# Splitting eight blocks of expert weights during the first attention

### Which function is being tuned?

```python
x = x + _L0_xattn_ref(_layernorm(x), ctx_1024, ctx_1024, ...)    # 16 heads of 16
x = x + _L0_ffn_ref(_layernorm(x), Wg, bg, W1, b1, W2, b2)       # 8 experts, 2 for each sequence
x = x + _L1_xattn_ref(ctx_1024, ctx_1024, _layernorm(x), mask, ...)
x = x + _L1_ffn_ref(_layernorm(x), W_fc, W_proj)

# _L0_ffn_ref
gate_logits = jnp.einsum('bsd,de->bse', x, Wg) + bg
top_vals, top_idx = jax.lax.top_k(gate_logits, TOP_K)
for i in range(TOP_K):
    e = top_idx[..., i].reshape(-1)[:batch]
    h = gelu(jnp.einsum('bsd,bdh->bsh', x, W1[e]) + b1[e][:, None, :])
    y = jnp.einsum('bsh,bhd->bsd', h, W2[e]) + b2[e][:, None, :]
    out = out + gate_scores[..., i:i + 1] * y
```

### Which lines change?

Eight blocks, the first 128 rows of each expert's W1, are loaded and split while the first attention runs: one in every fifth step, ScalarE at the end of its step, VectorE at the end of its. Their halves stand in two buffers of 16 KB per partition that live through the whole kernel; in the masked attention the same bytes hold the eight stacks qS and kS. The raw blocks go through four places in place of nine, and after the eighth split four more raw blocks are loaded there. The order of the blocks changes: the eight W1 blocks first, then W2, W1, W2 of each expert. The preparation has 24 blocks to split, of which 4 are loaded, and again thirteen places.

```diff
-AHEAD = 9
+AHEAD, SPLIT_AHEAD = 4, 8
...
-        qS = four("qS", [P, QB, PAIR * S], F16)
-        kS = four("kS", [P, QB, PAIR * S], F16)
+        if first:
+            qS, kS = (four(n, [P, QB, PAIR * S], F16) for n in ("qS", "kS"))
+        else:
+            qS, kS = ([t[:, 2 * i:2 * i + 2, :].rearrange("p e n -> p (e n)").rearrange("p (b n) -> p b n", b=QB)
+                       for i in range(4)] for t in halves)
...
+        def ahead_of(u, count):
+            n, at = divmod(u.no - 3, 5)
+            return n if n in range(count) and not at else None
...
+                    if first:
+                        n = ahead_of(u, SPLIT_AHEAD + AHEAD)
+                        if n is not None:
+                            split_ahead.load(sp, n)
+                        return
...
-                    if n not in range(len(raw_ahead) if first else 4) or at:
-                        return
-                    if first:
-                        raw, sem = raw_ahead[n]
-                        src = expert_sources(io)[n]
-                        sp.dma_start(raw_view(raw, src), src).then_inc(sem, 16)
-                    else:
+                    if n in range(4) and not at:
...
+                def high_ahead(u):
+                    n = ahead_of(u, SPLIT_AHEAD)
+                    if n is not None:
+                        split_ahead.high(act, n)
...
-                             (7, norm1)]
+                             (7, norm1), (4, high_ahead)]
...
+                def low_ahead(u):
+                    n = ahead_of(u, SPLIT_AHEAD)
+                    if n is not None:
+                        split_ahead.low(v, n)
...
-                             (1, lo_c), (8, norm1_stats)]
+                             (1, lo_c), (8, norm1_stats), (6, low_ahead)]
...
-    out = []
-    for e in range(EXP):
-        for i in range(2):
-            at = slice(i * KB // 2, (i + 1) * KB // 2)
-            out.append(io["L0_ffn_W1"][e].rearrange("(b p) n -> p b n", p=P)[:, at, :])
-            at = slice(i * HB // 2, (i + 1) * HB // 2)
-            out.append(io["L0_ffn_W2"][e].rearrange("(b p) n -> p b n", p=P)[:, at, :])
-    return out
+    def w1(e, i):
+        return io["L0_ffn_W1"][e].rearrange("(b p) n -> p b n", p=P)[:, i:i + 1, :]
+    def w2(e, i):
+        return io["L0_ffn_W2"][e].rearrange("(b p) n -> p b n", p=P)[:, i * HB // 2:(i + 1) * HB // 2, :]
+    rest = [block for e in range(EXP) for block in (w2(e, 0), w1(e, 1), w2(e, 1))]
+    return [w1(e, 0) for e in range(EXP)] + rest
...
-def expert_buffers(k, n_seq):
-    return {"w1_hi": k.sb("w1_hi", [P, EXP, KB, HID], F16), "w1_lo": k.sb("w1_lo", [P, EXP, KB, HID], F16),
+class SplitAhead:
+    def __init__(self, io, raw, halves, s_ld, s_hi, s_lo):
+        self.sources, self.raw, self.halves = expert_sources(io), raw, halves
+        self.s_ld, self.s_hi, self.s_lo = s_ld, s_hi, s_lo
+    def view(self, n):
+        return raw_view(self.raw[n % AHEAD], self.sources[n])
+    def load(self, sp, n):
+        if n >= AHEAD:
+            sp.wait_ge(self.s_lo, n - AHEAD + 1)
+        sp.dma_start(self.view(n), self.sources[n]).then_inc(self.s_ld[n % AHEAD], 16)
+    def high(self, act, n):
+        act.wait_ge(self.s_ld[n % AHEAD], 16 * (n // AHEAD + 1))
+        act.activation(self.halves[0][:, n:n + 1, :], self.view(n), ACT.Copy, scale=p2(W_X)).then_inc(self.s_hi, 1)
+    def low(self, v, n):
+        v.wait_ge(self.s_hi, n + 1)
+        v.scalar_tensor_tensor(out=self.halves[1][:, n:n + 1, :], in0=self.view(n), scalar=p2(W_X),
+                               in1=self.halves[0][:, n:n + 1, :], op0=ALU.mult, op1=ALU.subtract).then_inc(self.s_lo, 1)
+def expert_buffers(k, n_seq, halves):
+    more = [k.sb(f"w1_{x}", [P, EXP, HID], F16) for x in ("hi", "lo")]
+    return {"w1_hi": [halves[0], more[0]], "w1_lo": [halves[1], more[1]],
...
-def prepare_experts(kk, c, w, late, io, idx_d, first_raw, s_first):
-    EARLY, LAST = 9, 6
+def prepare_experts(kk, c, w, late, io, idx_d, split_ahead, spare):
+    EARLY, LAST = 14, 6
...
-    jobs = []
+    jobs = [(w["w1_hi"][0][:, e:e + 1, :], w["w1_lo"][0][:, e:e + 1, :]) for e in range(EXP)]
...
-        for i in range(2):
-            at = slice(i * KB // 2, (i + 1) * KB // 2)
-            jobs.append((w["w1_hi"][:, e, at, :], w["w1_lo"][:, e, at, :]))
-            at = slice(i * HB // 2, (i + 1) * HB // 2)
-            jobs.append((w["w2"][:, e, at, 0, :], w["w2"][:, e, at, 1, :]))
+        lower, upper = (w["w2"][:, e, i * HB // 2:(i + 1) * HB // 2, :, :] for i in range(2))
+        jobs += [(lower[:, :, 0, :], lower[:, :, 1, :]), (w["w1_hi"][1][:, e:e + 1, :], w["w1_lo"][1][:, e:e + 1, :]),
+                 (upper[:, :, 0, :], upper[:, :, 1, :])]
+    done = SPLIT_AHEAD
...
-    raw = first_raw + [t[:, :] for t in more]
+    raw = split_ahead.raw + [spare[:, i * HID:(i + 1) * HID] for i in range(5)] + [t[:, :] for t in more]
...
-    s_ld = s_first + [kk.sem(f"expert_ld{i}") for i in range(len(more))]
-    s_hi, s_lo, s_b, s_t, s_i = (kk.sem(f"expert_{x}") for x in ("hi", "lo", "b", "t", "i"))
+    s_ld = split_ahead.s_ld + [kk.sem(f"expert_ld{i}") for i in range(slots - AHEAD)]
+    s_hi, s_lo = split_ahead.s_hi, split_ahead.s_lo
+    s_b, s_t, s_i = (kk.sem(f"expert_{x}") for x in ("b", "t", "i"))
+    def slot(i):
+        return (i - done) % slots
...
-        return raw_view(raw[i % slots], sources[i])
+        return raw_view(raw[slot(i)], sources[i])
+    def loaded(i):
+        before = done // AHEAD if slot(i) < AHEAD else 0
+        return 16 * ((i - done) // slots + 1 + before)
...
-        for i in range(len(first_raw), slots):
-            sp.dma_start(view(i), sources[i]).then_inc(s_ld[i], 16)
+        for i in range(done + AHEAD, done + slots):
+            sp.dma_start(view(i), sources[i]).then_inc(s_ld[slot(i)], 16)
...
-        for i in range(slots, len(jobs)):
+        for i in range(done + slots, len(jobs)):
...
-            sp.dma_start(view(i), sources[i]).then_inc(s_ld[i % slots], 16)
+            sp.dma_start(view(i), sources[i]).then_inc(s_ld[slot(i)], 16)
...
-            act.wait_ge(s_ld[i % slots], 16 * (i // slots + 1))
+            act.wait_ge(s_ld[slot(i)], loaded(i))
...
-        low(v, range(EARLY))
+        low(v, range(done, EARLY))
...
-    return ({"sync": sync, "tensor": tensor, "scalar": lambda act: high(act, range(len(jobs) - LAST)), "vector": vector},
+    return ({"sync": sync, "tensor": tensor, "scalar": lambda act: high(act, range(done, len(jobs) - LAST)), "vector": vector},
...
-                                                 w["w1_hi"][:, bass.ds(e, 1), kb, cols].rearrange("p o n -> p (o n)"),
-                                                 w["w1_lo"][:, bass.ds(e, 1), kb, cols].rearrange("p o n -> p (o n)"),
+                                                 w["w1_hi"][kb][:, bass.ds(e, 1), cols].rearrange("p o n -> p (o n)"),
+                                                 w["w1_lo"][kb][:, bass.ds(e, 1), cols].rearrange("p o n -> p (o n)"),
...
-        first_raw = [region[:, i * HID:(i + 1) * HID] for i in range(AHEAD)]
-        s_first = [k.sem(f"first_raw{i}") for i in range(AHEAD)]
+        halves = [k.sb(f"w1_first_{x}", [P, EXP, HID], F16) for x in ("hi", "lo")]
+        split_ahead = SplitAhead(io, [region[:, i * HID:(i + 1) * HID] for i in range(AHEAD)], halves,
+                                 [k.sem(f"first_raw{i}") for i in range(AHEAD)], k.sem("expert_hi"), k.sem("expert_lo"))
...
-            attention(nc, k1, c, w, io, n_seq, True, list(zip(first_raw, s_first)))
+            attention(nc, k1, c, w, io, n_seq, True, split_ahead=split_ahead)
...
-            w = expert_buffers(k2, n_seq)
+            w = expert_buffers(k2, n_seq, halves)
+            spare = k2.sb("spare", [P, 5 * HID], F32)
...
-                most, rest = prepare_experts(kk, c, w, w_late, io, idx_d, first_raw, s_first)
+                most, rest = prepare_experts(kk, c, w, w_late, io, idx_d, split_ahead, spare)
...
-            experts(nc, k2, c, w, w_late, io, n_seq, region[:, 4 * HID:AHEAD * HID])
+            experts(nc, k2, c, w, w_late, io, n_seq, spare)
...
-            attention(nc, k3, c, w_late, io, n_seq, False, then=lambda k, *shared: spiking(k, w_late, io, n_seq, *shared))
+            attention(nc, k3, c, w_late, io, n_seq, False, halves=halves, then=lambda k, *shared: spiking(k, w_late, io, n_seq, *shared))
```

More of the change, by code:

```diff
@@ L478, in v4, with attention @@
     return t.rearrange("p (b n) -> p b n", b=KB)
-def attention(nc, k0, c, w, io, n_seq, first, raw_ahead=(), then=None):
+def attention(nc, k0, c, w, io, n_seq, first, split_ahead=None, halves=None, then=None):
     units = n_seq // PAIR
```

### Where does the old version spend its time?

How to read it: one execution, slowest core, us unless ns; L and a number is a source line. 1 busy time by engine, 2 the same in 40 slices (tenths; PEclk the granted TensorE clock), 3 DMA queues, 4 the chain that set the end, 5 groups by cost and what they waited for, 6 DMA issues and landing times. The chain is left out here.

```text
span 3888.0 us, 134428 instructions
## 1 busy us (share of the span) xinstructions
PE 3699.7 (95%) x47408; PEld 2875.9 (74%) x47408; DVE 3091.1 (80%) x5266; ACT 2208.8 (57%) x4529; POOL 2208.9 (57%) x3316
## 2 busy tenths in 40 slices
PE   5999999994899999999999996899999989999999
PEld 4777777772677777777777775566666658888888
DVE  4888888886777777777777775799889877777777
ACT  3777777775444444444444442577767764555554
POOL 5666666663354533333333334366656667887777
PEclk9999999997899999999999998899999999999999
DMA  4677777765333322222222223699999962333332
GB/s 123 187 210 206 211 213 219 215 201 160 99 81 80 81 66 74 65 74 65 67 71 65 74 62 87 157 211 212 219 209 209 213 151 80 79 75 76 79 75 72
DMA packets 834241, 502.59 MB, mean 129 GB/s; under 512 B 262037, under 2 KB 824408, under 8 KB 833480
## 3 DMA queue, kind: packets, MB, share of 16 engines
q1 hardware_dynamic: 832680, 493.49, 50.3%
q0 software_dynamic: 928, 0.49, 0.1%
HBM read 251.27 MB, written 214.96 MB: 120 GB/s over the span
## 5 line engine op out<-in xcount | busy, mean ns | idle before, releaser
L1506 ACT ACTIVATE all_region<-phase_loop_hid,phase_b1T 128x128 f32<-128x128 f32 x2048 | 586.1, 368 | 728.0 <-PE phase_loop_hid L193 693.5
L191 PE MATMUL phase_loop_hid<-phase_loop_moe_h,phase_w_hi 128*128 128x128 f16 x4096 | 728.1, 220 | 0.1
L193 PE MATMUL phase_loop_hid<-phase_loop_moe_h,phase_w_lo 128*128 128x128 f16 x4096 | 726.4, 219 | 0.0
L192 PE MATMUL phase_loop_hid<-phase_loop_moe_h,phase_w_hi 128*128 128x128 f16 x4096 | 726.4, 219 | 0.0
L1112 DVE TENSOR_REDUCE phase_loop_mx<-phase_loop_score 128x8 f32<-128x1024 f32 x512 | 625.8, 1222 | 100.6 <-PE phase_loop_score L875 94.8
L1472 PE MATMUL phase_loop_moe_y<-phase_w,all_region 128*128 x2048 | 693.6, 379 | 0.3
L1030 ACT ACTIVATE phase_loop_pt<-phase_loop_scoreT 128x1024 f32<-128x1024 f32 x448 | 458.6, 1024 | 271.5 <-PE phase_loop_scoreT L909 269.2
L1474 PE MATMUL phase_loop_moe_y<-phase_w,all_region 128*128 x2048 | 558.2, 273 | 0.0
L1524 DVE TENSOR_SCALAR all_region<-all_region 128x512 f16<-128x512 f32 x512 | 257.6, 503 | 248.6 <-PE phase_loop_moe_y L1474 192.8
L191 PEld LDWEIGHTS phase_loop_hid<-phase_loop_moe_h,phase_w_hi 128*128 x4096 | 400.6, 98 | 66.5 <-issue 0.4
L1527 DVE SCALAR_TENSOR_TENSOR all_region<-all_region 128x512 f16<-128x512 f32 x512 | 410.1, 801 | 17.6
(11 more groups left out here) (276 smaller groups left out, 9846.6 us busy)
## 6 DMA issues: line engine op xcount, KB each, us to landing
qk_scratch<-phase_loop_qk SPq DMA_DIRECT2D x192, 256.0 KB, 3.5
phase_loop_qS<-qk_scratch SPq DMA_DIRECT2D x768, 64.0 KB, 3.2
phase_loop_cin<-in_ctx SPq DMA_DIRECT2D x128, 256.0 KB, 4.6
x_scratch<-phase_loop_x SPq DMA_DIRECT2D x128, 256.0 KB, 3.1
h_scratch<-phase_loop_hr SPq DMA_DIRECT2D x128, 256.0 KB, 3.8
phase_loop_kS<-qk_scratch SPq DMA_DIRECT2D x384, 64.0 KB, 2.4
ks_scratch<-ct_scratch SPq DMA_DIRECT2D x384, 64.0 KB, 2.4
phase_loop_kS<-ks_scratch SPq DMA_DIRECT2D x128, 192.0 KB, 3.9
```

The source lines that it names most:

```text
L191: eng.matmul(out, l_hi, r_hi, start=start, stop=False)
L192: eng.matmul(out, l_hi, r_lo, start=False, stop=False)
L193: return eng.matmul(out, l_lo, r_hi, start=False, stop=stop)
L1506: i = act.activation(hf[n % NF][:, j, :], hid(u, n)[:, j * S:(j + 1) * S], ACT.Gelu, bias=w["b1"][:, bass.ds(e * HB + (4 * half + j), 1)], ...
```

### How long did it take before?

| what | value |
|---|---|
| time, median of 3 runs | 3884.21 us |
| profiled execution: its time / its span | 3889.76 us / 3888.0 us |
| busy share of the span, PE / DVE / ACT / POOL | 95% / 80% / 57% / 57% |
| first attention | from the start to about 925 us |
| preparation of the experts: first and last split on DVE | 938.97 us to 984.6 us |
| granted clock of PE over the profiled run | 0.979 of full speed |

### What did the forecast say?

The prediction took TensorE to bound the first attention and loads the preparation after its ninth block. Its sum was 3884.2 - 3.9 (preparation) + 3 (splits) + 1 (further loads), or 3884 us, range 3877 to 3892.

### Faster or slower?

Change in run time: -0.23%.

The changed kernel takes 3877.39 us (median of 19 runs, 3869.16 to 3883.96) against 3885.19 us for the kernel before (19 runs, 3879.55 to 3892.11). The ratio is 0.9977, with a 95% interval of 0.997 to 0.9983: faster by about 9 us of 3885, with 7 to 12 in the interval. The profiled execution of the changed kernel lies near the short end of its range (3871.73 us) and that of the kernel before near the long end of its own (3889.76 us), so the 18 us between them overstate the difference.

| stage | before | after |
|---|---|---|
| start to the first load issued in the preparation | 937.9 | 943.5 |
| from there to the experts' first load | 47.0 | 43.9 |
| from there to the experts' last addition (start of VectorE's last statistics) | 1409.2 | 1392.0 |
| from there to the end | 1494.0 | 1490.5 |

The account below looks back on a forecast made before the run.

Parts of the forecast that it names:

- 3.9 us gained in the preparation: Stage splitting the expert weights: it should end 3.9 us earlier, with 20 blocks still to load instead of 23.
- 4 lost in the first attention: First attention: 3 us of TensorE's time for eight splits and 1 us for further loads.
- do the same work in other places: Experts and masked attention: same work in other places, with no term for them in the sum.
- three fewer W1 loads of 1.29 us: Preparation: three fewer W1 blocks to load, 1.29 us each, end the stage 3.9 us earlier.
- eight fewer splits: Preparation: eight splits fewer at about 1.14 us on VectorE would seem to give 9 us; rejected for 3.9.
- the loads and not the splits bound the stage: Preparation: after the ninth block ScalarE waits for loads; blocks arrive 1.50 and 1.29 us apart, slower than either engine needs.
- 3 us were forecast for the splits: First attention: eight inserted splits cost TensorE 3 us, estimated at 0.4 us each.
- 1 for three more loads: First attention: three more loads at 0.3 us each cost 1 us.
- 0.4 us of TensorE: First attention: estimated TensorE time lost for each inserted split, 3 us for eight.
- row maxima that come late: First attention: maxima late by up to a split; TensorE already waits for their path through the scratch, 3.0 us in 4 waits.
- The idle 1.5 us per step of VectorE: First attention: VectorE has about 1.5 us free per pair of sequences; one split fills the rest of its step.

### Why was the prediction wrong?

The prediction was 3884 us, no change: 3.9 us gained in the preparation, 4 lost in the first attention, and nothing anywhere else. Measured are about 9 us of gain.

The main cause lies where nothing was expected. The step that failed is the sentence that the experts "do the same work in other places", by which their loop was put at no change; it gained 17.2 us. They do the same matmuls, but W1 now lies in two tensors in place of one, and with that 2048 of the operations in TensorE's instruction queue that make the addresses of an expert's weights change from a slow kind (listed as ISA, three register operations in one) to a quick one (one register addition). With W1 put into two tensors in the kernel before and nothing else changed, the experts' loop went from 1409.2 to 1392.6 us and the kernel to 0.9956 of its time, 17 us. With the slow operations brought back into the changed kernel, by data that begin 32 bytes later in one tensor, the loop was at 1409.9 us and the kernel at 1.0024, 9 us slower than before. With 4096 quick operations of the kernel before made slow, the loop took 1455.8 us. The place of the weights is not the cause: with them 32 bytes further on and the addresses quick, the loop took 1392.6 us too. What the change was made for, splitting eight blocks ahead, is a loss: 3.1 us gained in the preparation against some 8 to 9 lost in the first attention.

Why so few operations cost so much: in the loop TensorE is the engine that sets the time, busy 999.82 us of 1000. Its instructions come through a queue, and the operations that make the addresses stand in it between the matmuls. The products with W1 come in groups of 24 matmuls, eight triples, and eight groups for a pair of sequences. In most groups the supply keeps ahead, 1.39 us for a group in both kernels. In the first group of each pair, behind the gate's fourteen short products (one every 0.025 us) and the reading of the next expert numbers, it does not: such a group took 1.74 us before and 1.51 after, and triples of matmuls that take 0.165 us came every 0.23 to 0.24 us before. The Trainium skill says in Perfetto Trace Analysis, Sequencer Loop, that a sequencer pushes engine instructions into a queue and executes control instructions itself; the gaps of 0.14 us at the slow operations and 0.07 at the quick ones agree with that, though one gap of 0.16 or 0.17 us in a group stands at a quick operation and is not explained. Which of the two, the short products or the reading of the numbers, lets the supply fall behind was not separated, and neither was whether the slow operation costs by its own run or by its fetch.

What the profile could have told beforehand: a busy share of 100% was read as a loop in which only less work helps. In 1000 us, 12350 matmuls before and 12511 after both show as 1000 us of busy time. The Trainium skill warns in the opening note of Perfetto Trace Analysis that for judging how close a kernel is to roofline, its best possible time, matmul busy time is a bad metric because matmuls are pipelined, and this trace agrees. The gaps of 0.15 us were there to be read in the timeline of the kernel before.

The preparation: 3.9 us were forecast, from three fewer W1 loads of 1.29 us rather than from eight fewer splits, which would have given 9. Measured 3.1 (47.0 to 43.9 us). That the loads and not the splits bound the stage held: ScalarE waits for a load ahead of nearly every split, and with only four blocks loaded it even stood idle for 4 us before the first new one landed. But the number of loads alone does not give the time. With four blocks split ahead instead of eight the stage took 50.4 us for 24 loads, where the kernel before took 47.0 for 23: the first of these has four blocks ready at its start and the second nine, which is likely to count too.

The first attention: 3 us were forecast for the splits and 1 for three more loads. That it loses was right; the path was right in part, and the size was off. Each of eight splits was put at 0.4 us of TensorE, by way of row maxima that come late and of their transfer. The waits of TensorE for ScalarE and VectorE grew by 8.4 us, 1.05 a split, and with four splits by 4.1. Half of the 8.4 are waits for ScalarE to empty a bank (4.3 us), which the forecast did not name; the other 4.1 are for VectorE's row maxima, whose bank TensorE writes next, and the wait for their transfer did not grow (4.5 us against 4.8). The idle 1.5 us per step of VectorE did not absorb 1.2 us, because the split sits right ahead of what TensorE needs next. The 1 us for the further loads can't be checked: the wait for the transfer was 4.5 us with twelve loads, and with nine it was between 1.8 and 6.4 in four kernels with the old attention. Comparing the stage's end, it came 5.7 us later in the changed kernel and 9.7 with the slow addresses brought back, against 937.9 us before; the kernels with an unchanged attention ended it at 934.1 to 938.2, so 4 of these us are the spread of single runs. The mean of the two is 9.0 us above the mean of those four.

The sum of what was found: 17.2 gained by the addresses, 3.1 in the preparation, about 8 to 9 lost in the attention, which is 11 to 12; measured 9, with 7 to 12 in its interval. That the forecast came within 7 us of the measured 3877.4 is luck: a gain of 17 us that it did not have was set against an attention that lost twice what it allowed.

### What carries over to other kernels?

Where an operand's address depends on a number known only at run time, look at how the instruction queue makes it, and arrange the tensors so that one address follows from another by the cheap operation: the same shapes, the same offset inside. A change that "only moves data" can change these operations, for better or worse; compare the built instruction lists ahead of a forecast. When TensorE shows a busy share of 100%, count its instructions in a stretch of fixed length. And work that is put into another engine's idle time costs by what stands right behind it in that engine's order.

### What did the runs show of the hardware that was not expected?

- An address operation listed as ISA ahead of a matmul left gaps of 0.11 to 0.15 us in the first group of a pair, a plain register operation mostly 0.07 to 0.08 in the kernel before, with one gap of 0.16 or 0.17 in a group that is not explained; a matmul of 128 columns takes 0.055 us. With 4096 more of the slow kind the experts' loop took 46.6 us longer, with 2048 fewer 17 us less.
- A split of 1.05 us on ScalarE and 1.2 on VectorE, engines busy 183 and 222 us of 250, cost TensorE about 1.05 us of waits each, with eight of them as with four.
- Weights that begin 32 bytes further on are loaded as fast: the loop took 1392.6 us with them and without.
- Two kernels with identical work in the masked attention and the feed-forward network spent 1482.2 and 1494.8 us there. A difference of a few us between stages of two single profiles says nothing by itself.
